# One fused kernel for a per-batch channel mix and a quantised feed-forward layer: head and drain in another order, checks on ScalarE, and the residual of tiles 0 to 11 in six accumulating DMAs instead of three

**Profile.** One profiled execution on the slowest core, in us unless ns is written; L12 is line 12 of the kernel. 1 busy time (PEld: TensorE's weight loads), 2 busy tenths in 40 slices (PEclk: granted clock), 3 DMA queues, 4 the chain that ended last, 5 costly groups with the idle time before them and its releaser, 6 DMA issues.

```text
span 94.4 us, 1451 instructions
## 1 busy us (share of the span) xinstructions
PE 64.8 (69%) x417; PEld 39.3 (42%) x422; DVE 69.4 (74%) x154; ACT 58.4 (62%) x98; POOL 60.0 (64%) x62
## 2 busy tenths in 40 slices
PE   5879799985759679777797797887946652354000
PEld 5766579462435445344364254344424431010000
DVE  0540757949658899999999999999999968755000
ACT  0502053098789999499999989999998864100000
POOL 2055435065868988849899999899993425955000
PEclk9999999999999999999999999999999999755555
DMA  1669948788940330312218995903983702982991
GB/s 41 179 214 410 312 152 172 167 200 213 352 137 16 111 87 28 111 16 99 61 57 212 184 160 216 343 0 63 219 170 148 297 0 56 219 174 82 374 387 56
DMA packets 8041, 15.32 MB, mean 162 GB/s; under 512 B 2272, under 2 KB 2656, under 8 KB 7648
## 3 DMA queue, kind: packets, MB, share of 16 engines
q1 hardware_dynamic: 7152, 11.21, 37.5%
q0 software_dynamic: 512, 3.41, 18.1%
q10 hardware_dynamic: 368, 0.59, 1.7%
HBM read 7.61 MB, written 4.46 MB: 128 GB/s over the span
## 4 chain that ended last, share of the span: by engine, by line
DMA 22%; ACT 18%; issue 17%; POOL 13%; PE 10%; DVE 9%; SPq 3%; ACTq 1%; POOLq 0%
DMA picked<-in_mix_w,tokens 8%; DMA x_sb<-in_x 6%; ACT q_t L293 6%; ACT q L280 5%; POOL xs L216 5%; DMA tokens<-in_token 5%; POOL xm L230 4%; DMA picked_dram<-picked 3%; PE y_ps L584 3%; PE o_ps L645 3%; ACT qm L305 3%; POOL clipped L221 3%; ACT y_bf L273 2%; PE gu_ps L608 2%; SPq L189 2%
## 5 line engine op out<-in xcount | busy, mean ns | idle before, releaser
L216 POOL TENSOR_TENSOR xs<-y_bf,inv_in 128x1024 f32<-128x1024 bf16 x15 | 32.8, 2184 | 10.1 <-ACT y_bf L273 10.1
L608 PE MATMUL gu_ps<-raw,q_t 128*128 128x256 bf16 x128 | 17.3, 276 | 10.5 <-ACT q_t L293 10.1
L280 ACT ACTIVATE q<-xs,rscale 128x512 f32<-128x512 f32 x32 | 21.5, 716 | 4.4 <-DVE rscale L412 2.3
L584 PE MATMUL y_ps<-x_sb,mix_all 128*128 128x512 f32 x32 | 19.5, 696 | 1.8 <-DVE mix_all L370 0.9
L608 PEld LDWEIGHTS gu_ps<-raw,q_t 128*128 128x128 bf16 x128 | 10.9, 96 | 19.2 <-ACT q_t L293 16.7
L395 DVE TENSOR_REDUCE y_ps<-xs 128x2 f32<-128x1024 f32 x15 | 18.3, 1218 | 0.0
L273 ACT ACTIVATE y_bf<-y_ps 128x512 bf16<-128x512 f32 x16 | 9.4, 585 | 12.7 <-PE y_ps L584 12.7
L293 ACT ACTIVATE q_t<-qt_ps 128x1024 bf16<-128x1024 f16 x15 | 15.2, 1013 | 0.6 <-PE qt_ps L589 0.6
L589 PEld LDWEIGHTS qt_ps<-ident_f,q 128*128 128x128 f16 x128 | 8.1, 101 | 12.7 <-ACT q L280 10.8
L418 DVE TENSOR_TENSOR gu<-gu_ps,s_in 128x512 f32<-128x512 f32 x16 | 10.9, 684 | 2.3 <-PE gu_ps L608 2.3
L589 PE MATMUL qt_ps<-ident_f,q 128*128 128x128 f16 x128 | 10.3, 226 | 2.1 <-ACT q L280 2.1
(11 more groups left out here) (41 smaller groups left out, 63.5 us busy)
## 6 DMA issues: line engine op xcount, KB each, us to landing
x_sb<-in_x SPq DMA_DIRECT2D x16, 256.0 KB, 4.5
x_sb<-sums POOLq DMA_DIRECT2D x3, 1024.0 KB, 7.6
out<-x_sb SPq DMA_DIRECT2D x3, 1024.0 KB, 4.4
out<-res SPq DMA_DIRECT2D x4, 256.0 KB, 4.9
inv_in<-in_vectors ACTq DMA_DIRECT2D x1, 512.0 KB, 7.8
raw<-in_w_gate SPq DMA_DIRECT2D x1, 512.0 KB, 9.6
raw<-in_w_up SPq DMA_DIRECT2D x1, 512.0 KB, 10.7
raw<-in_w_down SPq DMA_DIRECT2D x1, 512.0 KB, 3.8
```

Source lines behind the costliest of these rows:

```text
L216: nc.gpsimd.tensor_tensor(xs[t % 2][:, :, :], y_bf[t % 2][:, :].unsqueeze(1).to_broadcast([P, 2, T]), inv_in[:, :, :], ALU.mult).then_inc( ...
L280: nc.scalar.activation(q[t % 2][:, m, :], xs[t % 2][:, m, :], ACT.Copy, bias=ROUND_TO_F16, scale=rscale[:, t, m:m + 1]).then_inc(q_done, 1)
L584: nc.tensor.matmul(y_ps[t % 2][:, :], mix_all[:, t, :], x_sb[:, t * T:(t + 1) * T], start=True, stop=True).then_inc(y_done, 1)
L608: last = nc.tensor.matmul(gu_ps[p][:, m, :], q_t[p][:, m, c, :], bf16_top(raw[j][:, m, c * I:(c + 1) * I]), start=(j == 0 and c == 0), sto ...
```

**Starting point.**

| what | value |
|---|---|
| median of 3 runs (lowest, highest) | 95.34 us (94.69, 96.09) |
| the profiled execution | 96.17 us, of which 94.4 us is the span from its first to its last instruction |
| busy share: DVE, PE, POOL, ACT | 74%, 69%, 64%, 62% |
| chain that ended last, by engine | DMA 22%, ACT 18%, issue 17%, POOL 13%, PE 10%, DVE 9% |
| bytes moved by DMA | 15.32 MB |

**Task.**

```python
W = weights[condition]                       # 64 x 32 x 32, condition is the token of each batch
y = einsum('bct,bcd->bdt', x, W).reshape(-1, 512).astype(bfloat16)
qg, sg = quant(y * inv_gate)                 # per row: s = max|.|/127, q = round(./s)
qu, su = quant(y * inv_up)
gate = (qg @ w_gate.T) * sg * s_wgate        # 512 -> 256
up   = (qu @ w_up.T) * su * s_wup
inter = clip(silu(gate) * up, -10, 10).astype(bfloat16)
qi, si = quant(inter * inv_inter)
out = x + (qi @ w_down.T) * si * s_wdown     # 256 -> 512
```

**Modification.** Six groups of edits, by place:

- **SP's loads.** The small tables that `choose` needs first travel in front of the keys in one short load; the rest of the keys, and the two halves of `inv_in`, are loads of their own (the second half on ACT's queue). The loads of `w_up` and of x tile 3 now stand behind the wait for the gather (`picked_in`) and the write of `picked_dram`, ahead of them before.
- **POOL's head.** The zeroing of `mix_all` stands ahead of the gather, not behind it.
- **Head of PE, ACT, DVE.** 28 warm products for 24, two times three more, no 12 ahead of `mix_in_batch(2)`; the transposes of tile 0 stand on either side of `mix_in_batch(2)`; ACT empties them around `y_out(2)`; `choose(3)` stands ahead of `place(1)`.
- **Checks.** `rest_in` leaves DVE (two in the head, one at i = 5) and becomes three ACT instructions with an accumulated sum in the drain; `add_rests` and `raise_flag` go to the very end.
- **Residual.** Six groups of two tiles, so six accumulating DMAs of 512 KB and six stores of 512 KB, in place of three and three of 1 MB.
- **Drain.** `intermediate(15)` ahead of `scales(17)`; `qm_out` of tiles 14 and 15 on ACT (`last_qm_out`); `down` of tiles 14 and 15 into PSUM banks of their own (`o_bank`), so that they don't wait for `down_out` of the tile before; 36 products of `keep_warm` between.

```diff
-    WARM_UP = 24
+    WARM_UP = 28
-    GROUP = 4
-    GROUPS = 3
+    GROUPS = tuple((2 * g, 2 * g + 2) for g in range(6))
+    GROUPED = GROUPS[-1][1]
+    RING = 8
...
+        def o_bank(t):
+            if t < TILES - 2:
+                return o_ps[:, :]
+            return qt_ps[1 - t % 2][:, :, :, :].rearrange("p a c r -> p (a c r)").bitcast(F32)
...
             def store_group(g):
+                a, b = GROUPS[g]
                 sp.wait_ge(added[g], 16)
...
             def add_group(g):
-                pool.wait_ge(ffn_done, (g + 1) * GROUP)
-                pool.wait_ge(y_done, (g + 1) * GROUP)
-                pool.dma_start(x_sb[:, g * GROUP * T:(g + 1) * GROUP * T],
-                               sums[:, g % 2 * GROUP:(g % 2 + 1) * GROUP, :].rearrange("p t c -> p (t c)"),
+                a, b = GROUPS[g]
+                pool.wait_ge(ffn_done, b)
+                pool.wait_ge(y_done, b)
+                pool.dma_start(x_sb[:, a * T:b * T],
+                               sums[:, a % RING:a % RING + b - a, :].rearrange("p t c -> p (t c)"),
                                accum_op=ALU.add).then_inc(added[g], 16)
...
+            def last_qm_out(t):
+                act.wait_ge(qmt_done, t + 1)
+                act.wait_ge(down_done, t - 1)
+                nc.scalar.activation(qm_t[t % 2][:, :, :], qmt_ps[:, t % 2, 0:IC, :], ACT.Copy,
+                                     bias=-float(OFFSET)).then_inc(qmt_out, 1)
+
+            def rest_in(m):
+                act.wait_ge(w_in[m], 16)
+                if m > 0:
+                    act.wait_ge(rest_done, m)
+                nc.scalar.activation(q[0][:, :, :].rearrange("p a b -> p (a b)"), low_bits(raw[0][:, m, :]), ACT.Copy,
+                                     accum_out=rest_most[:, m:m + 1]).then_inc(rest_done, 1)
...
+            quantise_mid(TILES - 2)
+            last_qm_out(TILES - 2)
+            rest_in(0)
+            quantise_mid(TILES - 1)
+            last_qm_out(TILES - 1)
+            rest_in(1)
+            rest_in(2)
...
-                if i == 5:
-                    rest_in(2)
...
+            intermediate(TILES - 1)
+            scales(TILES + 1)
+            down_out(TILES - 4)
+            amax_mid(TILES - 1)
+            scales(TILES + 2)
+            down_out(TILES - 3)
+            down_out(TILES - 2)
+            down_out(TILES - 1)
```

More of the change, by code:

```diff
@@ L129, in adaln_ffn @@
         again_x = sem("again_x")
-        added = [sem(f"added{g}") for g in range(GROUPS)]
+        added = [sem(f"added{g}") for g in range(len(GROUPS))]
         group_stored = sem("group_stored")
@@ L197, in _ @@
                 load(t)
-            for g in range(GROUPS):
+            for g in range(len(GROUPS)):
                 store_group(g)
-            for t in range(GROUP * GROUPS, TILES):
+            for t in range(GROUPED, TILES):
                 store(t)
-            sp.wait_ge(group_stored, 16 * GROUPS)
+            sp.wait_ge(group_stored, 16 * len(GROUPS))
             for p in range(RES):
@@ L257, in _ @@
                     smooth_mid(i - 6)
-                if i - 9 >= 0 and (i - 9) % GROUP == GROUP - 1 and i - 9 < GROUP * GROUPS:
-                    add_group((i - 9) // GROUP)
-                if GROUP * GROUPS <= i - 9 < TILES - 1:
+                for g, (_, end) in enumerate(GROUPS):
+                    if i - 9 == end - 1:
+                        add_group(g)
+                if GROUPED <= i - 9 < TILES - 1:
                     residual(i - 9)
@@ L281, in quantise, with first_q_out @@
                                          scale=rscale[:, t, m:m + 1]).then_inc(q_done, 1)
+            def first_q_out(m):
+                act.wait_ge(qt_done, m + 1)
+                nc.scalar.activation(q_t[0][:, m, :, :], qt_ps[m][:, m, :, :], ACT.Copy,
+                                     bias=-float(OFFSET)).then_inc(qt_out, 1)
             def q_out(t):
[L284 to L289, removed]
                 act.wait_ge(qt_done, t + 2)
@@ L332, in _ @@
             act.dma_start(tokens[:, :], token.unsqueeze(1)).then_inc(token_in, 16)
-            act.dma_start(inv_in[:, :, :].rearrange("p a b -> p (a b)"),
-                          vectors[:, 0:2 * T].to_broadcast([P, 2 * T])).then_inc(inv_in_in, 16)
+            act.dma_start(inv_in[:, 1, :], vectors[:, T:2 * T].to_broadcast([P, T])).then_inc(inv_up_in, 16)
             act.preload_act_table(ACT.Silu)
-            for i in range(TILES + 6):
+            y_out(0)
+            y_out(1)
+            quantise(0)
+            first_q_out(0)
+            y_out(2)
+            first_q_out(1)
+            for i in range(3, TILES + 3):
                 if exists(i - 2):
@@ L350, in _ @@
                     act.wait_ge(stored[p], 16)
-                act.wait_ge(group_stored, 16 * GROUPS)
-                for t in range(GROUP * GROUPS):
+                act.wait_ge(group_stored, 16 * len(GROUPS))
+                for t in range(GROUPED):
                     act.dma_start(x_sb[:, t * T:(t + 1) * T], x_rows[t * P:(t + 1) * P, :]).then_inc(again_x, 16)
@@ L510, in _ @@
             place(3)
-            rest_in(0)
             amax_in(1)
             scales(1)
-            rest_in(1)
-            for i in range(2, TILES + 6):
+            for i in range(2, TILES + 1):
                 if exists(i - 6):
@@ L675, in _ @@
             select(0)
+            keep_warm(3)
             mix_in_batch(0)
             select(1)
+            keep_warm(3)
             mix_in_batch(1)
@@ L680, in _ @@
             select(3)
-            keep_warm(FILL)
-            for i in range(2, TILES + 6):
+            first_transpose(0)
+            mix_in_batch(2)
+            first_transpose(1)
+            for i in range(3, TILES + 3):
                 if exists(i - 3):
@@ L692, in _ @@
                     down(i - 6)
-                if i == TILES + 3:
-                    add_rests()
+            keep_warm(FILL)
+            transpose_mid(TILES - 2)
+            down(TILES - 3)
+            keep_warm(FILL // 2)
+            down(TILES - 2)
+            keep_warm(FILL)
+            transpose_mid(TILES - 1)
+            keep_warm(FILL // 2)
+            down(TILES - 1)
+            add_rests()
             pe.wait_ge(flag_done, 1)
```

117 lines of the change are left out of this document (63 added, 54 removed).

**After the run.** New time over old: 0.951, so faster.

The changed kernel takes 90.99 us in the median of four runs, the kernel before 95.54 us in the four runs beside it: ratio 0.951, 95% interval 0.941 to 0.961. The profiled execution took 91.09 us, with a span of 89.2 us in place of 94.4.

A forecast was written before the change was run, and what follows sets the result against it. The end was taken as bound by stores, the steady part by DVE and ACT, the head's second half by DMAs. Terms -4.1 - 1.2 + 0.9 + 0.4 = -4.0 us took the median from 95.34 to 91.3 us; 8-in-10 range 88.3 to 93.3.

The forecast's parts named there:

- The head's two sizes: Before tile 4's load: 768 KB now ahead of it, 1.85 us later; gather landing sooner, 1.5 us earlier.
- the drain's cover: At the end: without the reordered drain, the last store begins 1.5 us later and takes back 0.9 of the 4.1.
- Tail, minus 4.1: At the end: the last two-tile group lands after 4.9 us, not 7.61, with fewer bytes left; minus 4.1 us.
- Drain, no gain of its own: Last tiles: tile 15 reaches its store earlier, but the store queue is busy until 88.25; worth nothing by itself.
- Check, minus 1.2: Steady part, near the sixth tile: the third weight's check leaves DVE, where it was on the chain; minus 1.2 us.
- Three more issues, plus 0.9: Steady part: three more DMA issues on POOL delay its smooth operations and so DVE; plus 0.9 us.
- Head, plus 0.4: Head: the load of x tile 4 lands 1.85 us later less 1.5 for the earlier gather; plus 0.4 us.
- "lighter" rival: Head and POOL: gather lands 3 us earlier and an issue costs POOL by bytes; 88.7 us, chance 0.22.
- Clock: Rival, head: with 12 warm products gone, TensorE's clock stays low, 1.7 us lost per tile; 98 us with four, chance 0.04.

The follow-up runs named there:

- seventh kernel: The changed kernel with the drain's order undone (loops run to the end as before, the three checks last on ACT): 91.15 us, ratio 0.954.
- eighth kernel: The changed kernel with two groups of four tiles and one of two, the residual of tiles 10 to 14 by GpSimd: 89.5 us, ratio 0.930.

**Why the prediction was right, step by step.**

It gave 91.3 us; the median is 90.99. The tail, the check and the issues held in mechanism and size. The head's two sizes were wrong, the drain's cover was hardly needed, and one gain, a DMA engine that is no longer late, was not foreseen. That the sum came so near owes something to luck: in the profiled spans the gain is 5.2 us where it said 4.0, and about half of the difference lies in which execution of the kernel before was profiled.

- **Tail, minus 4.1.** Landing 5.16 us where 4.9 was said (bytes set it: the packets were as many). The store's data follow 0.85 us later and take 4.2 us, both as said. From the issue of the last group to the end of the span it is 11.32 us in place of 16.13, minus 4.81; the 0.7 beyond the forecast is the late DMA engine (minus 1.0), less the later landing. The prediction took the 2.07 us from the end of the data to the end of the span over from the kernel before; they became 1.1. Groups of four in the changed kernel give 4.2 of the tail back. The Trainium skill's fit (DMA: Bandwidth & Descriptors, "Anatomy of one DMA") gives an estimate of 3.2 us for this landing; the trace disagrees, with 5.16, and a median of 4.6 over the six.
- **Drain, no gain of its own.** Right; but the cover of 0.9 us was sized too large. The prediction kept tile 15 at its old distance from the issue (9.22 us) and let the data end 9.98 behind it. Undone in the changed kernel, tile 15 is 8.84 behind the issue, and the data end 10.7 behind it, so 0.9 became 0.2 us of the medians and 0.4 in the traces.
- **Check, minus 1.2.** 1.13 us in place; 0.8 at the end, give or take half a microsecond.
- **Three more issues, plus 0.9.** Plus 0.88 from tile 6 to 14 (30.06 against 29.18), taken back whole by both kernels with groups of four there. An issue takes 0.87 to 0.95 us with 4 KB rows as with 8 KB rows, and the operation behind it 2.44 in place of 2.15; that ended the "lighter" rival, which needed an issue that costs by bytes.
- **Head, plus 0.4.** The term with the wrong sizes: minus 0.15 was measured. The 768 KB were charged 1.85 us as if the load of x tile 4 stood right behind them. But SP issues `w_up` at 13.29 and x tile 4 at 18.76, and the engines move the bytes in those 5.5 us (97% and 100% busy from 14 to 18): the load took 6.29 us in place of 5.85, 0.44 more. And the gather landed 0.6 us earlier in this trace, not 1.5; in the other ten traces with these loads it landed at 11.76 to 12.51, 0.8 to 1.6 us earlier than the 13.33 of the kernel before. The two errors cancel but for half a microsecond, which is luck.
- **Clock.** By the durations it rose at about 20 us, as before. The rival read PE as busy without a gap up to the rise; the earlier trace rows show a wait of 0.41 us ahead of `gate_up(0)`, which already took only 1.10. What it feared didn't come, but another fall did: in one trace of a variant the granted clock went from 1.00 to 0.50 in the wait for x tile 4, and the tiles behind came 2.5 us later.

**What to carry to other kernels.**

Where a queue of transfers sets the end, look at what must land before its last stores may start, and count from the issue: halving the last adding DMA, or letting an engine add the last tiles, was worth more than any work on the last tile's own chain. A transfer's size can't be chosen by itself: a smaller last piece lands later if the store of the piece ahead is still in the queue (6.34 us in place of 5.16), and each piece costs the issuing engine the same (0.87 to 0.95 us here). Where an engine's wait moves from one place to another, as the wait for x tile 4 did here, look at what that idle time does to its clock.

**What the runs showed of the hardware that was not expected.**

- One DMA engine of 16 ran on alone for 1.1 to 1.2 us at the end in the kernel before and in its variant with groups of two. In the traces with the new head it was half a microsecond at most (0.4 with groups of four, 0.5 with four, four, two and two). The seventh kernel has the old drain's order and didn't show it, so that order alone doesn't bring it; what does is open.
- The gather's landing hardly depends on when it is issued. Issued at 4.48 us in the eighth kernel it landed at 11.96 (7.48 us), at 5.84 in the seventh at 11.76, at 6.92 in the changed kernel at 12.74, the latest of the eleven traces with these loads; with 768 KB more ahead, in three traces, at 13.33 to 13.61. That fits a gather that comes when the loads ahead have left the engines, but isn't shown to be the cause.
- An ACT instruction with an accumulated sum brings a second one of 0.19 us behind it.
